# One-hot node columns made by comparison in every layer of a graph network, instead of built once, stored and read back

**Trace summary.** How to read it: one execution, slowest core, us unless ns; L and a number is a source line. 1 busy time by engine, 2 the same in 40 slices (tenths; PEclk the granted TensorE clock), 3 DMA queues, 4 the chain that set the end, 5 groups by cost and what they waited for, 6 DMA issues and landing times.

```text
span 4833.9 us, 88366 instructions
## 1 busy us (share of the span) xinstructions
PE 3940.2 (82%) x19918; PEld 2078.8 (43%) x19918; DVE 3728.3 (77%) x7706; ACT 916.2 (19%) x2096; POOL 2344.4 (48%) x2290
## 2 busy tenths in 40 slices
PE   0003259999999769999997879999996699999976
PEld 0001124444444464444444734444446444444455
DVE  7799666777776567888885768888876678888856
ACT  3000244444444340000000420000003300000024
POOL 6306214655555212666664116666660156666620
PEclk9998789999999989999998989999998899999988
DMA  5000014444444604555556125455544145555560
GB/s 172 13 0 8 25 55 128 130 131 133 128 132 138 206 3 132 156 155 153 156 156 185 66 89 153 152 155 157 155 160 140 51 147 155 153 157 156 159 184 28
DMA packets 298125, 593.25 MB, mean 123 GB/s; under 512 B 86441, under 2 KB 189299, under 8 KB 297515
## 3 DMA queue, kind: packets, MB, share of 16 engines
q1 hardware_dynamic: 201656, 374.22, 23.9%
q0 software_dynamic: 81136, 189.91, 15.1%
q10 hardware_dynamic: 14976, 25.62, 1.4%
HBM read 441.52 MB, written 152.13 MB: 123 GB/s over the span
## 4 chain that ended last, share of the span: by engine, by line
PE 72%; DVE 10%; issue 5%; POOL 5%; DMA 3%; ACT 2%; SPq 2%; DVEq 0%; ACTq 0%; POOLq 0%; PEldq 0%
PE bank L1569 32%; PE bank L1576 32%; PE bank L1550 3%; POOL pos_d L740 2%; DMA split<-dense_d 2%; PE bank L1654 2%; DVE split L1067 2%; POOL accL L735 1%; DVE accL L982 1%; DVE accL L983 1%; SPq L434 1%; PE bank L1629 1%; POOL accL L729 1%; SPq L426 0%; PE bank L1543 0%
## 5 line engine op out<-in xcount | busy, mean ns | idle before, releaser
L807 POOL DMA_INDIRECT rows<-table,listed x1828 | 1788.8, 979 | 968.4 <-DVE accL L1294 498.5
L1240 DVE TENSOR_TENSOR scr<-scr,bank 128x481 f32<-128x481 f32 x2496 | 1628.3, 655 | 622.4 <-PE bank L1569 489.2
L1569 PE MATMUL bank<-RE,split 126*128 126x481 bf16 x5850 | 1514.8, 368 | 50.5 <-DVE split L1229 30.2
L1576 PE MATMUL bank<-RE,split 125*128 125x481 bf16 x5850 | 1512.4, 368 | 0.0
L1569 PEld LDWEIGHTS bank<-RE,split 126*128 126x128 bf16 x5850 | 570.8, 98 | 680.9 <-issue 60.1
L1576 PEld LDWEIGHTS bank<-RE,split 125*128 125x128 bf16 x5850 | 570.9, 98 | 630.1 <-issue 15.3
L577 ACT ACTIVATE scr<-bank,col 128x481 bf16<-128x481 f32 x650 | 430.9, 666 | 507.9 <-PE bank L1550 498.0
L1569 PE MATMUL bank<-scr,split 126*128 126x481 bf16 x1950 | 504.6, 367 | 6.2 <-DVE split L1229 3.8
L1576 PE MATMUL bank<-scr,split 125*128 125x481 bf16 x1950 | 502.0, 366 | 0.0
L583 ACT COPY scr<-bank 128x481 f32<-128x481 f32 x52 | 29.2, 562 | 2405.6 <-PE bank L1576 2390.6
L1294 DVE TENSOR_TENSOR accL<-accL,rows 128x384 f32<-128x384 f32 (+2 forms) x664 | 344.7, 519 | 0.5
(11 more groups left out here) (291 smaller groups left out, 3091.9 us busy)
## 6 DMA issues: line engine op xcount, KB each, us to landing
RE<-ohd SPq DMA_DIRECT2D x395, 601.2 KB
ohd<-scr SPq DMA_DIRECT2D x650, 120.2 KB
rows<-table,listed POOLq DMA_INDIRECT x1828
dense_d<-scr ACTq DMA_DIRECT2D x104, 240.5 KB
accL<-left POOLq DMA_DIRECT2D x40, 625.0 KB, 19.5
table<-accL SPq DMA_DIRECT2D x48, 250.0 KB
split<-dense_d SPq DMA_DIRECT2D x16, 750.0 KB, 27.7
split<-dense_d SPq DMA_DIRECT2D x8, 875.0 KB, 39.3
```

The lines of the kernel that those rows point to most:

```text
L807: nc.gpsimd.indirect_dma_start(ring[:, b * GC + k, :], None, table, bass.IndirectOffsetOnAxis(ap=listed[:, c:c + 1], axis=0)).then_inc(col ...
L1240: nc.vector.tensor_tensor(accM[k % 2], accM[k % 2], G[k % RING][:, 0:CH], ALU.max).then_inc(S["g_used"], 1)
L1569: ins = nc.tensor.matmul(G[k % RING][:, 0:CH], split[0:NP + 1, ORDER[k], q, 0:2 * D], columns_of(k, NP + 1), start=q == 0, stop=q == 2)
L1576: ins = nc.tensor.matmul(SB[:, 0:CH], split[0:NP, ORDER[k], q, D:3 * D], columns_of(k, NP), start=k == 0 and q == 0, stop=k == TILES - 1 a ...
```

**Old kernel.**

| | us |
|---|---|
| median of 3 runs (4830.3 to 4832.23) | 4831.33 |
| the profiled execution's own time | 4835.66 |
| its span | 4833.9 |
| PE busy | 3940.2 (82%) |
| DVE busy | 3728.3 (77%) |
| POOL busy | 2344.4 (48%) |
| ACT busy | 916.2 (19%) |
| chain that ended last: the dense matmuls, L1569 and L1576 | 32% and 32% |
| mean granted clock of TensorE | 0.958 |

**Task.**

```python
msg = jnp.concatenate([h[src], h[dst]], axis=1) @ WM + bM
s = segment_sum(msg, dst);  mean = s / denom
var = relu(segment_sum(msg * msg, dst) / denom - mean * mean);  std = sqrt(var + 1e-30)
mx = segment_max(msg, dst);  mn = segment_min(msg, dst)
agg = concatenate([mean, mx, mn, std, var, s], axis=1)
h_neigh = concatenate([agg, agg * amp, agg * att], axis=1)
hu = (concatenate([h, h_neigh], axis=1) @ WU + bU) / sqrt(n)
out = leaky_relu(batchnorm(hu) @ Wmix + bmix, 0.01) + h
h = relu(batchnorm(out)) + h
```

**Change tried.** The setup turns the kept sources into one table of numbers, `vd`, with 50 x 6266 entries in bf16: for each block and node the place of the source in the block, or one that no row matches. In every layer the sync queue loads five blocks of a chunk of it (482 nodes now) to all 126 partitions, and one VectorE comparison with the partition's own number gives the five one-hot matrices. The expansion, the Relus, the stores and the loads of `ohd` are gone. The sorts have the tile as the innermost index; the 50 steps of the block numbers are a clamp (min, max) between the stages of the second sort. The layers no longer wait for the scatter of `pos_d`; the gathered columns are laid over blocks 132 to 616 in layer 0 and 56 to 574 in the others (58 to 592 before). Most dense results are loaded for the update part within the last chunk, and the blank rows of the table are written by three DMAs in place of two GpSimd memsets.

```diff
-CH = 481
+CH = 482
-EBLK = 2
+EBLK = 3
-COL0, COL1 = 58, 592
+COL_SPANS = [(132, 616), (56, 574)]
-M_GROUPS = [(0, 2), (2, 8), (8, 14), (14, 21), (21, HALF)]
+M_GROUPS = [(0, 4, 8), (4, 10, 24), (10, 16, 32), (16, 23, 40), (23, HALF, TILES)]
...
# sync queue
-            def keep(c, g, b):
-                wait(sp, "oh_ready", (c * GROUPS + g) * RING + b + 1)
-                sp.dma_start(ohd[ds(c * GROUPS + g, 1), :, b, :].rearrange("o p n -> (o p) n"), OH[:, b, 0:CH]).then_inc(oh_st[b], 16)
-            def fetch(l, c, g, ahead):
-                wait(sp, "dense_done", (l * NCH + c) * TILES + g * RING + 2 * RING)
-                sp.dma_start(BK[g % STREAM], ohd[ds(ahead, 1), :, :, :].rearrange("o p k n -> (o p) (k n)")).then_inc(oh_ld[g % STREAM], 16)
+            def fetch_numbers(l, c, g, slot):
+                first = isinstance(l, int) and isinstance(c, int) and c * GROUPS + g < 2
+                if not first:
+                    wait(sp, "cmp", l * (NCH * GROUPS) + c * GROUPS + g - 1)
+                sp.dma_start(VB[slot][0:NP + 1, :].rearrange("p (k n) -> p k n", k=RING),
+                             numbers[g:g + 1, :, ds(c * CH, CH)].to_broadcast([NP + 1, RING, CH])).then_inc(vb_ld[slot], 16)
...
+            def load_dense(l, step):
+                for g, (j0, j1, after) in enumerate(M_GROUPS):
+                    if not step - RING < after <= step:
+                        continue
+                    chunks = NCH - 1 if j1 * 2 * NP <= (NCH - 1) * CH else NCH
+                    wait(sp, "dense_done", (l * NCH + NCH - 1) * TILES + after + RING)
+                    wait(sp, "st_m", (l * NCH + chunks) * 16 + 16)
+                    wait(sp, "st_s", (l * NCH + chunks) * 16 + 16)
+                    r = slice(j0 * 2 * NP, j1 * 2 * NP)
+                    for k, v in enumerate((MT, ST)):
+                        sp.dma_start(v[:, r], dense_d[k, :, r]).then_inc(m_ld[g], 16)
...
# ScalarE
-                def relu(c, k):
-                    nc.scalar.activation(OH[:, k % RING, 0:CH], X[k % 2][:, 0:CH], ACT.Relu, bias=oneh).then_inc(S["oh_ready"], 1)
...
# VectorE, setup
-                view = lambda v: as_key(v).rearrange("p (x r g h e) -> p x r g h e", r=2, g=k // (2 * d), h=2, e=d)
+                view = lambda v: as_key(v).rearrange("p (x r g h e) -> p x r g h e", r=2, g=k // (2 * d), h=2, e=d * TILES)
...
-                    nc.vector.scalar_tensor_tensor(EB[s % EBLK][:, 0:FC], b1T[:, 0:FC], float(s + 1), loc1T[:, 0:FC],
-                                                   ALU.is_equal, ALU.mult).then_inc(S["e_ready"], 1)
+                nc.vector.tensor_scalar(EB[k % EBLK][:, 0:2 * half_w], codeT[:, 0:2 * half_w], 2.0 ** (s - 61), 2.0 ** (s - 62),
+                                        ALU.min, ALU.max).then_inc(S["e_ready"], 1)
...
# VectorE, layers
+                def compare(g):
+                    b = g % STREAM
+                    wait(dve, vb_ld[g % 2], l * (16 * NCH * GROUPS // 2) + 16 * (g // 2 + 1))
+                    if g >= STREAM:
+                        wait(dve, "dense_done", l * (NCH * TILES) + (g - STREAM + 2) * RING)
+                    nc.vector.tensor_scalar(BK[b][0:NP + 1, :], VB[g % 2][0:NP + 1, :], answers[0:NP + 1, :], None,
+                                            ALU.is_equal).then_inc(S["cmp"], 1)
...
+                            greatest(n0 + c * TILES, k, k < 2)
+                            if at % RING == 1 and at // RING + 2 < NCH * GROUPS:
+                                compare(at // RING + 2)
...
# TensorE
-                def expand(c, k):
-                    s = ORDER[k]
-                    nc.tensor.matmul(X[k % 2][:, 0:CH], EXP[0:89, s % VK, :], R[0:89, s // VK, ds(c * CH, CH)],
-                                     start=True, stop=True).then_inc(S["x_ps"], 1)
...
-                        if stored:
-                            if k % RING == 0:
-                                wait(pe, oh_ld[(k // RING) % STREAM], (l * NCH + c) * (16 * GROUPS // STREAM) + 16 * (k // RING // STREAM) + 16)
+                        if k % RING == 0:
+                            wait(pe, "cmp", l * (NCH * GROUPS) + c * GROUPS + k // RING + 1)
```

More of the change, by code:

```diff
@@ L100 @@
 SLOT_COLS = [sum(w for _, _, w in COL_GROUPS[b::RING_G]) for b in range(RING_G)]
-COL0, COL1 = 58, 592
[L102 to L122, removed]
+COL_SPANS = [(132, 616), (56, 574)]
+REST = RT * ROUND
 BINS = ROUND + 4
-COUNTING = max(MORE_ITS + 2, P)
+COUNTING = P
 BIG_TILES = -(-(E // (ROUND + 1)) // P)
@@ L193, in build @@
         first_r = sb("first_r", [P, RT])
-        idx = sb("idx", [P, BODY], I32)
+        idx = sb("idx", [P, 1], I32)
+        blank_row = sb("blank_row", [1, 3 * 2 * D], BF16)
         bins64 = sb("bins64", [P, ROUND])
-        colo = sb("colo", [1, TT], I32)
+        tops_of, first_of, extra_of, number_of = (sb(f"round_{n}", [1, ROUND], I32) for n in ("tops", "first", "extra", "number"))
         sums_u = sb("sums_u", [P, HALF])
@@ L206, in build @@
         bank = [ctx.enter_context(nc.psum_tensor(f"bank{i}", [P, 512], F32)) for i in range(8)]
-        X, G, SB = [bank[0], bank[1]], [bank[2 + i] for i in range(RING)], bank[7]
+        G, SB = [bank[2 + i] for i in range(RING)], bank[7]
         TPS, APS, UPS, BPS = [bank[0], bank[1]], [bank[2], bank[3]], [bank[4], bank[5]], [bank[6], bank[7]]
@@ L237, in build @@
         flat_split = split[:, :, :, :].rearrange("p s k w -> p (s k w)").bitcast(F32)
-        MT = flat_split[:, 0:2 * FC]
-        ST = flat_split[:, 2 * FC:4 * FC]
+        MT, ST = (flat_split[:, k * BLOCK_W * HALF:k * BLOCK_W * HALF + 2 * FC] for k in range(2))
         Lv = accL[:, 0:TILES * ACCW].rearrange("p (a j f) -> p a j f", a=2, j=HALF)
@@ L358, in build @@
         win_g = [sem(f"window_found{i}") for i in range(5)]
-        oh_st = [sem(f"onehot_stored{i}") for i in range(RING)]
-        oh_ld = [sem(f"onehot_loaded{i}") for i in range(STREAM)]
+        vb_ld = [sem(f"numbers_loaded{i}") for i in range(2)]
         l_ld = [sem(f"left_loaded{i}") for i in range(5)]
@@ L404, in _, with fetch_after @@
                 sp.dma_start(WAB[r, :, 64 * h:64 * h + 64], WM[:, 0:64, :].rearrange("l k n -> k l n")).then_inc(S["ld_wab"], 16)
-            sp.wait_ge(S["sc_pos"], 16 * TILES)
-            sp.wait_ge(S["ready"], 1)
-            sp.dma_start(XP[:, :, :], pos_d.rearrange("(p t) f -> p t f", t=RT)).then_inc(S["pos_ld"], 16)
+            with nc.allow_non_contiguous_dma(reason="the last columns of a row"):
+                sp.dma_start(vd[:, N:QP], zeros[0:TILES, :]).then_inc(S["vd_st"], 16)
+            sp.wait_ge(S["v_ev"], BATCHES)
+            for h in range(2):
+                for a in range(2):
+                    to = vd[h * VROWS:(h + 1) * VROWS, 0:N].rearrange("k (j a n) -> k j a n", a=2, n=NP)[:, :, a, :]
+                    sp.dma_start(to, V[64 * h + 32 * a:64 * h + 32 * a + VROWS, 0:FC].rearrange("k (j n) -> k j n", n=NP)).then_inc(S["vd_st"], 16)
+            sp.wait_ge(S["vd_st"], 16 * 5)
+            numbers = vd.rearrange("(g k) q -> g k q", k=RING)
+            def fetch_numbers(l, c, g, slot):
[4 more added lines that the diff above has]
+                             numbers[g:g + 1, :, ds(c * CH, CH)].to_broadcast([NP + 1, RING, CH])).then_inc(vb_ld[slot], 16)
+            def fetch_after(l, c, g):
+                if g + 2 < GROUPS:
+                    fetch_numbers(l, c, g + 2, g % 2)
+                else:
+                    fetch_numbers(l, c + 1, g + 2 - GROUPS, g % 2)
+            for g in range(2):
+                fetch_numbers(0, 0, g, g)
             def load_weights(l):
@@ L448, in _ @@
-            with sp.Fori(0, LAYERS) as l:
[L449 to L486, removed]
@@ new lines, in blank_rows @@
+            def blank_rows(l):
+                wait(sp, "t_ps", l * HALF + 1)
+                for k in range(3):
+                    sp.dma_start(split[NP:NP + 1, :, k, 0:2 * D],
+                                 blank_row[:, k * 2 * D:(k + 1) * 2 * D].unsqueeze(1).to_broadcast([1, TILES, 2 * D])).then_inc(S["blank"], 16)
+            with sp.Fori(0, LAYERS) as l:
+                blank_rows(l)
+                for g in range(GROUPS):
+                    fetch_after(l, 0, g)
+                    if g < BATCHES:
+                        store_table(l, g)
+                load_weights(l)
+                with sp.Fori(1, NCH - 1) as c:
+                    for g in range(GROUPS):
+                        fetch_after(l, c, g)
+                for g in range(GROUPS):
+                    load_dense(l, g * RING)
+                    if g + 2 < GROUPS:
+                        fetch_after(l, NCH - 1, g)
+                load_dense(l, TILES)
+                for g in range(2):
+                    fetch_numbers(l + 1, 0, g, g)
@@ L494, in _ @@
             sp.wait_ge(S["fin_st"], 160)
-            for b in range(STREAM):
-                sp.wait_ge(oh_ld[b], 16 * (LAYERS * NCH * GROUPS // STREAM + 1))
+            for b in range(2):
```

(137 more changed lines are left out.)

508 lines of the change are left out of this document (185 added, 323 removed).

**Estimate beforehand.** It took VectorE, then the scatter and block numbers, to bound the setup and TensorE the dense parts. Terms -275 - 105 - 100 + 60 + 6 = -414 us gave 4417 us, stated as 4430, range 4360 to 4540 us.

**Outcome.** The edit saved 8.4% of the run time.

| us | before | after |
|---|---|---|
| median | 4831.78 (4 runs) | 4424.68 (4 runs, 4423.43 to 4429.92) |
| span of the profiled execution | 4833.9 | 4421.5 |
| first dense matmul of layer 0 | 678.4 | 418.4 |
| dense part, layers 0, 1, 2, 3 | 948.1, 808.0, 807.8, 807.5 | 835.4, 815.1, 812.8, 811.7 |
| from its end to the first transpose | 17.5, 13.6, 14.2, 13.6 | 1.5, 1.5, 1.5, 1.5 |

The ratio is 0.916, with a 95% interval of 0.9144 to 0.9175. The stretches are read from the first and last dense matmul in TensorE's timeline. Their differences give the span's: setup -260, layer 0's dense part -113, the other three +16, the gaps behind the dense parts -53, the update parts +1 (layer 0 alone +34, the others -33), and -4 between a layer's first matmuls and its dense part (four layers together), in sum -412.

A forecast was written before the change was run, and what follows sets the result against it.

The forecast's parts named there:

- Setup: Between the ranks and layer 0: layers no longer wait 275 us, dense work starts near 400 us instead of 678, -275 us.
- clamps ahead of the ranks: In the setup: 50 clamp passes move ahead of the ranks, at 0.98 us each, about 48 us.
- Sorts: In both setup sorts: with the tile innermost all instructions should cost about 0.4 us, worth about 60 us.
- Shorter passes on keys: In the setup: shorter passes on clamped keys give some 20 us.
- Layer 0: Layer 0's dense part: 650 expansions leave 4497 matmuls, with about 35 us for late, denser gathered columns, -105 us.
- The load behind the dense part: Every layer, after the dense part: the 29 us load nearly vanishes, -25 us each, -100 us.
- Comparisons: VectorE in the dense parts: exactly full while columns are joined, some waiting, +20 us in each of layers 1 to 3, +60 us.
- 482 columns: In the layers: chunks of 482 columns cost +6 us.
- The rival: In four layers: comparison at a quarter of the pace, 2.9 us, at least 280 us each, near 5400 us; slower 0.03.

**Why the prediction was right.**

The main cause: layer 0 starts 260 us earlier, and its 650 expansion matmuls are gone from TensorE (-113 us in its dense part), while the comparisons that replace them, 456 us of VectorE's time, fit beside TensorE. The dense parts of layers 1 to 3 grew by 16 us, and with the dense results loaded late again they took 4 us less than before. The forecast was 4430 us, the measurement 4424.7; the total was closer than the terms.

- **Setup, forecast -275, measured -260.** The step said that the layers no longer wait for the 275 us between the ranks of the nodes and layer 0, and that 48 us of clamps ahead of the ranks are paid for by cheaper sorts and key passes. Three parts, by runs. In the kernel before with only the 50 block-number passes made clamps, 0.97 us instead of 3.4, layer 0 began 87 us earlier (4743.2 us in all). In the changed kernel made to wait for the scattered lists it began 76 us later (4496.9 us): that much is hidden by starting before they are there. The 97 us between the two are the rest of the change in the setup, the packing, the memsets, the squares and the sorts among it; these were not taken apart. The 275 us stretch was thus no single wait that one skips. 50 clamps at 48 us were right (45.5 us busy in the trace).
- **Sorts, forecast -60, measured -39 (131 to 92 us busy).** This sub-term missed. A piece of 1.77 us on the chain of waits and a mean of 0.86 us were taken to leave 0.4 us for the other instructions. But of the 120 instructions of 800 elements 72 took 0.57 us already, 32 took 0.87 to 1.0 and only 16 took 1.9 to 1.98; with the tile innermost all take 0.57.
- **Shorter passes on keys, forecast -20, measured at most -3.** Those of contiguous 16-bit keys did shrink (3.5 to 1.8 us). But passes that turn between key order and tile order grew: the predicated copy from 3.7 to 14.3 us, a cast from 1.8 to 7.5, a reduction from 3.5 to 6.1. With the sorts and clamps taken off, VectorE's way to the ranks is at most 3 us shorter than before. So the ranks were known at 406 us, where the forecast's terms make 371 (403 + 48 - 60 - 20). What made up for most of it is the way from there to the first dense matmul: it took 12 us, and the forecast had left about 29, from 371 to "near 400".
- **Layer 0, forecast -105, measured -113 in the dense part**, and the cause was the one named: with one unused matmul per block put back in layer 0 alone its dense part took 938.8 us, where the old one took 948.1 and the new one 835.4. The forecast allowed 35 us in the dense part for late gathered columns; it took 20 us more than the dense parts of the other layers. Left out was that the rest (the rows gathered by GpSimd) is then late at the end too: the update part of layer 0 waited 36 us for it and took 34 us longer than before. With the last column moved from block 616 to 574 that wait went, and the dense part grew by 39 us (4434.6 us in all): GpSimd gathers without a pause, one in 1.35 us, from 650 us on. Before that it stood idle for 77 us, its buffers full, until VectorE joined the first column at block 132; with layer 0 held back by 76 us it stood 100 us, and the wait at the end stayed (37 us). What a first block earlier than 132 would give back was not run.
- **The load behind the dense part, forecast -100.** The step said that it nearly vanishes, 25 us a layer. TensorE's waits for dense results were 87 us in all in the kernel before and are gone: 59 us behind the dense parts, and 29 us in three second waits, after the transposes had begun. (In layer 1 they began 12 us into the 29 us stretch that the forecast took as the gap, so most of both waits was in it.) The gap behind the dense parts fell from 59 to 6 us, -53, and the update parts of layers 1 to 3 by 33 us. With the load put back behind the dense part the kernel took 4452.1 us: TensorE waits 53 us again, yet the early load is worth only 27 us net, since its transfers hold up the numbers for the comparisons (VectorE's waits for them are 90 us with it, 42 without). The 33 us stay off with the late load, where the second waits (29 of them) don't appear either; the division of the dense results into groups, which also changed, was not run apart.
- **Comparisons, forecast +60 and +6 for 482 columns, measured +16.** The step said that VectorE would be exactly full and some waiting would show. The price was right: 0.74 us was assumed, the record of one is 0.85 us (median) and the next instruction starts 0.76 us after it. VectorE was 584 of 600 us busy in a stretch of layer 1, and yet TensorE did 2933 matmuls in it, 2940 before. The waiting that the step foresaw did not show. With the dense results loaded late the dense parts of layers 1 to 3 took 2419.6 us, against 2423.3 in the kernel before and 2439.6 in the changed one, so the 16 us belong to the early load, beside which three comparisons in layer 1 wait for their numbers. That the buffers between the two engines absorbed the rest is a reading; no run varied them. That the margin is thin was right: with every comparison doubled the kernel took 4685.6 us, 261 more, and VectorE was 596 of 600 us busy.
- **The rival**, a comparison with a per-partition operand at a quarter of the pace, 2.9 us, did not come: 0.85 us for 2410 elements is 0.35 ns an element, and the clamp with immediate operands took 0.31. (Its price, 280 us in each of four layers, makes about 5480 us with the forecast's other terms, not 5400.) The Trainium skill, "VectorE: DVE Perf Modes" (What auto-detection actually checks), says that 16-bit operations with one source, in SBUF, can run in the 4x mode, and `tensor_tensor` in a 2x mode at most; the traces agree, 0.31 ns an element for the clamp against 0.62 for a 1600-element sort instruction (0.99 us).

So the sum (-414 forecast, -412 measured in the span) came out because misses cancelled: the setup (15 us), the load (14, with the 33 us off the update parts counted to it) and the late rest of layer 0 (34, left out) came out 63 us worse than forecast, and the comparisons (50), layer 0's dense part (8) and the starts of the layers (4) 62 us better. If the 16 us are counted to the early load, whose price they are, the load is 30 us worse and the comparisons 66 us better, and the sum stays.

**What to carry to other kernels.**

Work on an engine that is not the bound is free up to a sharp edge. Look at the busy time in the very stretch that the new work joins: one comparison per five blocks took VectorE from 528 to 584 us busy of 600 and cost nearly nothing, a second one took 248 matmuls, 51 us of TensorE's time, out of a like 600. Don't add the records themselves: the 98 comparisons have 85 us of records, and 528 + 85 would be 613 of 600, since records overlap.

When a start is moved ahead of a chain, look at what that chain feeds, and then at what holds the fed engine: the gathers of layer 0 began 87 us behind TensorE, but GpSimd then stood 77 us for VectorE's first join, and the time came back at the end of the layer.

A load moved from behind a stage into it pays for what it delays there: of a 53 us gap 27 us were won.

**What the runs showed of the hardware.**

GpSimd's indirect DMAs stretch with what VectorE runs. In the kernel before, a scatter took 3.02 us, in step with the passes of two 16-bit SBUF inputs, which took 3.33 each (GpSimd and VectorE in its timeline; the passes are a run of four):

```profile
423.92 13.38 DVE L1067 SCALAR_TENSOR_TENSOR split<-split 128x3125 bf16<-128x3125 bf16 x4
425.16 3.02 POOL L740 DMA_INDIRECT pos_d<-accL,scr  x1 [0.30 <-issue]
...
428.48 3.02 POOL L740 DMA_INDIRECT pos_d<-accL,scr  x1 [0.30 <-issue]
```

With clamps of 0.98 us in its place, one every 1.33 us, it took 2.36 us, and 0.97 us with VectorE silent. In the changed kernel, beside the running greatest, whose second input is in PSUM, it keeps to 0.97 us, and with one comparison beside it, it is 1.26 us:

```profile
428.21 0.66 DVE L1153 TENSOR_TENSOR scr<-scr,bank 128x482 f32<-128x482 f32 x1 [0.57 <-PE bank L1474]
429.16 0.97 POOL L671 DMA_INDIRECT pos_d<-accL,nid  x1 [0.30 <-issue]
...
430.01 0.84 DVE L1168 TENSOR_SCALAR RE<-RE,col 126x2410 bf16<-126x2410 bf16 x1
430.43 1.26 POOL L671 DMA_INDIRECT pos_d<-accL,nid  x1 [0.31 <-issue]
```

The gathers of the layers took 1.05 us each on the mean where they took 0.98. The Trainium skill, "GPSIMD Engine Reference" (1. Specifications), says that GpSimd's SBUF interfaces are shared with VectorE and contended by instructions with two SBUF inputs or in a 2-port mode; these rows agree.

The other surprise is the price of an order: 3200 elements moved between key order and tile order cost 4.5 ns each in the predicated copy (14.3 us), where the same operation in one order took 3.7 us:

```profile
L919 DVE COPY_PREDICATED accL<-split,accL 128x3200 f32<-128x3200 int32 x1 | 3.7, 3695 | 0.0
```
